# Two moves in the written order of a fused attention and expert kernel: bias copies on ScalarE, a gate clamp on VectorE

## The chip, the cores and the metric

The kernel runs on one core of one Trainium2 chip. The metric is the device time of one execution in microseconds. Before the change three runs gave 176.65, 176.97 and 178.61, with the median 176.97. The profile is one further execution, which took 177.17.

## The reference, cut to what matters

There are 1,024 tokens of width 512 in two sequences. Two modulated layers follow each other on the residual stream:

```
mod = silu(c) @ wmod                       # six rows per sequence: sa ca ga sb cb gb
ga, gb = clamp away from zero: sign * max(|g|, 0.25)
h = layernorm(x) * (1 + ca) + sa
x = x + ga * attention(h)                  # linear attention: sig_q = elu(q)+1; (sig_q M) / (sig_q z); Wo
h = layernorm(x) * (1 + cb) + sb
x = x + gb * ffn(h)                        # h @ base_W + base_b, router softmax, 8 rank-16 experts
```

Only every fourth query head enters, so there are 8 heads of 128. The matrices M and Wo are folded into one per head. The second layer multiplies h by one matrix of 656 columns: 512 of the base, 128 of the experts' first factor, 15 of the router and one of padding. Its bias row `fbias` is added by starting the accumulation from it.

## The kernel before, in words

Products are in split precision: each factor is kept as a rounded part and a rest (`hi` and `lo`), and three matmuls, hi by hi, hi by lo and lo by hi, make one product. The tokens are 8 tiles of 128, four to a sequence. The order of the instructions on each engine is written out by hand, one stream per engine, and semaphores join the streams. No planner moves anything: an instruction behind a waiting one waits too.

**First layer.** The streams walk over 16 units `u`, one for each sequence and head. TensorE computes the queries of a unit (`query`, L933), ScalarE the exponential (`exp_q`, L475 and L477), VectorE the feature map (`sig_q`, L667). Between the units lie other jobs. On VectorE `apply(t)` (L622) normalises tile t for the first norm: tiles 4 and 5 ahead of `sig_q(3)`, tiles 6 and 7 ahead of `sig_q(4)`. TensorE transposes the four normalised tiles behind unit 4 (`ln1_transpose`, L907), as it needs them for the second sequence, whose queries begin with unit 8. `gate_cols(g)` (L657 to L660) reads the transposed modulation row of a gate from PSUM, reduces it, finds the sign, and clamps: four small operations, each waiting for the one before. `gate_cols(0)` stands at the head of unit 4 and `gate_cols(1)` at the head of unit 14. Their result goes through a transpose of TensorE (`gate_transpose`, L896, behind `query(5)`), a copy of ScalarE (L489), and a round trip through memory that SyncE issues. Modulation row 3 may enter that bank (`mod_rows(3)`, L883) only when ScalarE has copied the first gate's. GpSimd meanwhile splits the query weights, then adds the four Wo slices by accumulating DMAs (`wo_add`, L364). Folds of M and Wo (L984) come at units 13 to 15.

**Second layer.** Eight steps `s` follow. In step s TensorE projects tile s through the folded matrices (`project`, L1005), transposes tile s-1 of the second norm (`ln2_transpose`, L918), and does the second layer's product of tile s-2 in two halves of 328 columns (`ffn`, L1021 to L1023; half 1, with the router, goes first), and from step 3 on the experts' second product of tile s-3 (`lora`, L1042). The product accumulates onto a bank that ScalarE has filled with the bias beforehand: `bias_init(t)` is two copies of 128 by 328 from `fbias` into the two PSUM banks of the tile (L523), and `ffn` waits for the semaphore `bias_set`. For tile 0 it waits for the last split of the folded matrices (`mwl_ready`) and for the bias row's load, for tile 1 for the first sequence's eight normalised queries (`qn_ready`).

ScalarE's list in a step before the change is: the rounded copies of two queries in steps 2 and 3 (`q_hi`, L484), `bias_init(s-2)`, `ln2_tile(s-1)` (four modulations L433 and a rounded copy L464), `hw_hi(s-3)` (L509), `ln2_apply(s)` (the norm's scale and shift, L451), and `route_exp(s-2)` (L528). `ln2_apply(s)` waits for GpSimd's three small operations on the statistics (L315, L317, L322). VectorE's list is `attn_out(s)` (L781 and L783), the statistics (L614, L616), the rest parts (`ln2_lo`, L628, and `hw_lo`, L813), in steps 1 and 2 the normalisation of four queries each (`q_norm`, L697), and the router's chain (L788 to L806). GpSimd splits the queries that VectorE has normalised (L349, L351, L358) in steps 1 to 3. `project(4)`, the first tile of the second sequence, waits for these splits in three lots of heads: 0 to 3, 4 and 5, 6 and 7.

Of the kernel before, what the change touches and what calls it, by code (L numbers as in the profile page):

```python
# [57 lines left out]
def build(nc, x_d, c_d, wmod_d, wq_d, bq_d, z_d, wo_d, m_d, fw_d, lb_d, fb_d, map_d, out_d):  # L58
    with ExitStack() as ctx:
# [72 lines left out]
        def ln_tile(n):  # L132

            return sig[1][:, n - 2, :] if n in (2, 3, 6, 7) else hn[:, n % 2, :]
# [275 lines left out]
        def _(act):  # L410
# [19 lines left out]
            def modulate(n, layer, b, k, dst, src):  # L430

                shift, scale = mod1(k, b) if layer == 0 else (mods[:, i, k, b:b + 1] for i in (2, 3))
                return act.activation(dst, src, ACT.Identity, bias=shift, scale=scale)  # L433
# [12 lines left out]
            def ln2_apply(t):  # L446
                if t == 0:
                    act.wait_ge(den_out, 32)
                act.wait_ge(t_done, TILES + t - 1)
                act.wait_ge(shift_ready, t + 1)  # L450
                act.activation(ln_tile(TILES + t), x_sb[:, t, :], ACT.Identity, bias=rs[:, 1, 2, t:t + 1],  # L451
                               scale=rs[:, 1, 1, t:t + 1]).then_inc(hn_ready, 1)

            def ln2_tile(t):
                n = TILES + t
                act.wait_ge(t_done, n + 1)
                act.wait_ge(mods_ready, 4)
                if t >= 2:
                    act.wait_ge(f_done, t - 1)
                for k in range(KC):  # L460
                    ins = modulate(n, 1, t // TPB, k, ps_den[:, k * P:(k + 1) * P], ps_den[:, k * P:(k + 1) * P])
                ins.then_inc(full_ready, 1)
                act.wait_ge(full_ready, n - 1)
                act.activation(h2[:, t % 2, 0, :, :].rearrange("p k t -> p (k t)"), ps_den[:, :],  # L464
                               ACT.Copy).then_inc(hi_ready, 1)
# [13 lines left out]
            def q_hi(n):  # L479
                b, h = divmod(n, HEADS)  # L480
                if h == 0:
                    act.wait_ge(q_done, HEADS * (b + 1))
                act.wait_ge(qn_ready, n + 1)
                act.activation(qhi[b][:, h, :], sig[b][:, h, :], ACT.Copy).then_inc(qh_act, 1)  # L484
# [6 lines left out]
            def den_rows(b):  # L491
                act.wait_ge(den_done, 2 * b + 2)
                if b == 0:
                    act.wait_ge(t_done, TILES)
                act.activation(hn[:, 0, :], ps_den[:, :], ACT.Copy).then_inc(den_sb, 1)
# [9 lines left out]
            def hw_hi(t):  # L505
                act.wait_ge(hwT_done, t + 1)
                if t >= 2:
                    act.wait_ge(l_done, t - 1)
                act.activation(hwT[:, t % 2, 0, :], ps_mod[:, 0:P], ACT.Copy).then_inc(hwh_ready, 1)  # L509

            def bias_init(t):

                if t == 0:
                    act.wait_ge(mwl_ready, HEADS)
                    act.wait_ge(bias_in, 16)
                elif t == 1:
                    act.wait_ge(qn_ready, HEADS)
                elif t == TILES - 2:
                    act.wait_ge(og_ready, TILES)
                else:  # L520
                    act.wait_ge(fg_ready, 2 * (min(t, TILES - 2) - 1))
                for half in (1, 0):
                    act.activation(ffn_bank(t)[half][:, 0:FH], fbias[:, half * FH:(half + 1) * FH],  # L523
                                   ACT.Copy).then_inc(bias_set, 1)

            def route_exp(t):
                act.wait_ge(rmax_ready, t + 1)
                act.activation(sm[:, t % 2, 0, 0:NR], ffn_bank(t)[1][:, FB + ER:FB + ER + NR], ACT.Exp,  # L528
                               bias=sms[:, t % 2, 0, 0:1], accum_out=sms[:, t % 2, 0, 1:2]).then_inc(rexp_ready, 1)
# [32 lines left out]
            for s in range(TILES):  # L562
                if s == 0:
                    den_rows(1)
                if s in (2, 3):
                    q_hi(4 * s)
                    q_hi(4 * s + 2)
                if s >= 2:
                    bias_init(s - 2)
                if s >= 1:  # L570
                    ln2_tile(s - 1)
                if s >= 3:
                    hw_hi(s - 3)
                if s == TILES - 1:
                    bias_init(TILES - 2)
                    route_exp(s - 2)
                ln2_apply(s)
                if 2 <= s < TILES - 1:
                    route_exp(s - 2)
# [10 lines left out]
        def _(dve):  # L590
            steps = [0]

            def step(ins):

                steps[0] += 1
                ins.then_inc(setup, 1)
                dve.wait_ge(setup, steps[0])
# [20 lines left out]
            def apply(t):  # L618
                if t in (4, 5):
                    dve.wait_ge(t_done, t - 3)  # L620
                dve.wait_ge(rstd_ready, min(t // 2 + 1, 3))
                dve.tensor_scalar(ln_tile(t), x_sb[:, t, :], mv[:, 0, t, 0:1], rs[:, 0, 1, t:t + 1],  # L622
                                  ALU.subtract, ALU.mult).then_inc(hn_ready, 1)
# [22 lines left out]
            def mod_finish(i, n):  # L646

                dve.wait_ge(modT_done, {0: 1, 1: 2, 3: 4, 4: 5}[n])
                src = mod_bank([0, 1, 3, 4][i]).rearrange("p (k q r) -> p k r q", k=KC, q=4)[:, :, 0:B, :]
                dst = mods[:, i, :, :]  # L650
                dve.tensor_reduce(dst, src, AX.X, ALU.add).then_inc(mods_ready, 1)

            def gate_cols(g):

                dve.wait_ge(modT_done, 3 * g + 3)
                raw, sign, lim = (gcol[:, i, :, :] for i in range(3))
                step(dve.tensor_reduce(raw, ps_mod[:, :].rearrange("p (k q r) -> p r k q", k=KC, q=4)[:, 0:B, :, :], AX.X, ALU.add))  # L657
                step(dve.tensor_scalar(sign, raw, 0.0, 0.5, ALU.is_ge, ALU.subtract))
                step(dve.scalar_tensor_tensor(out=lim, in0=raw, scalar=4.0, in1=sign, op0=ALU.mult, op1=ALU.mult))
                dve.scalar_tensor_tensor(out=raw, in0=lim, scalar=2.0 * GATE_MIN, in1=sign, op0=ALU.max,  # L660
                                         op1=ALU.mult).then_inc(gcol_ready, 1)
# [42 lines left out]
            def mw_lo(h):  # L704
                dve.wait_ge(mwh_ready, h + 1)
                dve.tensor_tensor(MW[1][:, h, :], ps_fold[h][:, :], MW[0][:, h, :].bitcast(F32), ALU.subtract).then_inc(mwl_ready, 1)
# [28 lines left out]
            for u in range(UNITS):  # L735
                for h in FOLD_STEPS.get(u - 1, ()):
                    mw_lo(h)
                if u in (4, 14):
                    gate_cols(u // 14)
                if u in (9, 12):  # L740
                    mod_finish(u // 3 - 1, u // 3)
                if u in (3, 4):
                    apply(2 * u - 2)
                    apply(2 * u - 1)
                if u == 8:
                    dve.memset(rfull[:, :], 0.0).then_inc(rfull_zero, 1)
                    dve.wait_ge(rfull_zero, 1)
                if u == 9:
                    recip(0)
                if 11 <= u < 15:  # L750
                    q_norm(2 * (u - 11))
                    q_norm(2 * (u - 11) + 1)
                if 12 <= u:
                    q_lo(2 * (u - 12))
                sig_q(u)
                if u == 1:
                    x_stats(6, 7)
                if u == 4:
                    dve.wait_ge(z_in, 16)
                    dve.wait_ge(const, 4)  # L760
                    for a in range(2):
                        dve.tensor_copy(zcol[:, 4 * a:4 * a + 4, a::2],
                                        zin[:, 4 * a:4 * a + 4].unsqueeze(2).broadcast_to([P, 4, 16])).then_inc(zcol_ready, 1)
                for n in LN1_STEPS.get(u, ()):
                    ln1_lo(n)
                if u == 8:
                    dve.wait_ge(map_in, 16)
                    step(dve.tensor_copy(mapf[:, :], mapi[:, :]))
                    for e in range(E):
                        step(dve.tensor_scalar(oneh[:, e, :], mapf[:, :], float(e), SCALING, ALU.is_equal, ALU.mult))  # L770
# [396 lines left out]
```

## Time and profile before

| | |
|---|---|
| median of three runs | 176.97 us |
| the profiled execution | 177.17 us |
| its span, first to last instruction | 175.3 us |
| time of that execution outside the span | 1.87 us |
| TensorE matmul busy | 162.9 us, 93% |
| VectorE, ScalarE, GpSimd busy | 104.4, 78.3, 77.5 us |
| mean granted TensorE clock | 0.994 of full speed |
| the chain that ended last, TensorE's share | 74% |

How to read it: busy time counts what an engine executes. A matmul's end is modelled and overlaps the next one's start, so a gap of TensorE is read from the starts as well as from the idle time. The number in square brackets in a row of the timeline is the engine's idle time just before that group, and behind the arrow stands what ended it.

### The profile page before, as it was taken

The numbers are of one execution on the slowest core, as the hardware profiler recorded it, in microseconds if no ns is written. First come the engines' busy times: TensorE is split into PE (matmuls) and PEld (weight loads), VectorE is DVE, ScalarE is ACT, GpSimd is POOL, SyncE is SP. The second block draws the span as 40 slices with busy tenths as digits, with TensorE's granted clock in tenths as the row PEclk, the third lists the DMA queues.
The fourth block names the chain that finished last, engine by engine and source line by source line (L and its number), as shares of the span: only waits on it lengthen the run. The fifth ranks groups of instructions, "written<-read, shape, count | busy, mean of one in ns | idle before, by whom it ended". The sixth has DMA issues, their size and how long they took to land.

```text
span 175.3 us, 2419 instructions
## 1 busy us (share of the span) xinstructions
PE 162.9 (93%) x842; PEld 125.1 (71%) x842; DVE 104.4 (60%) x256; ACT 78.3 (45%) x165; POOL 77.5 (44%) x99
## 2 busy tenths in 40 slices
PE   6777989889999999999999989999999999999990
PEld 2343648578556876466668869898988989899980
DVE  4824672544575177555605798669664647657683
ACT  3016464409964445646411472662542516347410
POOL 2345779801011146353993269998130222202132
PEclk9999999999999999999999999999999999999997
DMA  4999999999999999301100930000101010100104
GB/s 141 336 369 413 419 414 419 421 295 211 215 256 234 235 250 232 141 11 64 57 4 8 351 127 4 0 0 0 64 2 60 0 60 4 62 0 0 60 0 180
DMA packets 7371, 26.80 MB, mean 153 GB/s; under 512 B 1576, under 2 KB 1848, under 8 KB 5184
## 3 DMA queue, kind: packets, MB, share of 16 engines
q1 hardware_dynamic: 6352, 20.37, 30.3%
q0 software_dynamic: 864, 6.29, 17.3%
q8 instruction: 6, 0.10, 0.2%
q14 instruction: 5, 0.04, 0.1%
q10 hardware_dynamic: 144, 0.00, 0.0%
HBM read 24.52 MB, written 2.14 MB: 152 GB/s over the span
## 4 chain that ended last, share of the span: by engine, by line
PE 74%; DMA 8%; POOL 6%; DVE 5%; issue 2%; ACT 1%; SPq 1%; ACTq 0%; DVEq 0%
PE bank L1005 22%; PE bank L933 18%; PE bank L1021 5%; PE bank L1023 5%; PE bank L1022 5%; DMA ring<-wmod_dram 4%; PE bank L984 4%; DMA ring<-wq_dram 4%; POOL WQ L341 3%; PE bank L883 3%; PE bank L1042 3%; PE bank L947 2%; PE bank L918 2%; POOL WQ L334 1%; PE bank L907 1%
## 5 line engine op out<-in xcount | busy, mean ns | idle before, releaser
L933 PE MATMUL bank<-HT,WQ 128*128 128x512 f32 x192 | 48.8, 401 | 2.3 <-ACT HT L433 1.4
L933 PEld LDWEIGHTS bank<-HT,WQ 128*128 128x128 f32 x192 | 34.7, 188 | 15.2 <-issue 3.9
L433 ACT ACTIVATE bank<-bank,mods 128x128 f32<-128x128 f32 (+1 forms) x38 | 16.3, 478 | 20.7 <-PE bank L918 20.7
L1005 PE MATMUL bank<-MW_hi,ql 128*128 128x512 f32 x64 | 25.0, 391 | 0.0
L667 DVE SCALAR_TENSOR_TENSOR sig<-bank,bqs,et 128x512 f32<-128x512 f32 x16 | 12.0, 750 | 20.9 <-ACT et L477 20.9
L475 ACT ACTIVATE et<-bank,bqs 128x512 f32<-128x512 f32 x16 | 11.0, 685 | 26.6 <-PE bank L933 26.6
L1021 PE MATMUL bank<-WQ,HT 128*128 128x328 f32 x64 | 21.2, 331 | 0.7 <-ACT bank L523 0.7
L1023 PE MATMUL bank<-WQ,HT 128*128 128x328 f32 x64 | 20.0, 313 | 0.0
L315 POOL TENSOR_SCALAR rs<-mv 128x1 f32<-128x1 f32 (+2 forms) x11 | 2.3, 212 | 32.9 <-DVE mv L616 32.7
L395 POOL TENSOR_TENSOR x_sb<-et,x_sb 128x512 f32<-128x512 f32 x7 | 9.0, 1289 | 15.8 <-DVE et L830 15.7
L364 POOL DMA_DIRECT2D wosum<-wo_dram x6 | 5.6, 1002 | 22.4 <-DMA wosum<-wo_dram 22.4
L781 DVE TENSOR_TENSOR et<-bank,gates 128x512 f32<-128x512 f32 x8 | 5.5, 690 | 16.0 <-PE bank L1005 16.0
L1022 PE MATMUL bank<-HT 128*128 128x328 f32 x48 | 15.0, 312 | 0.0
L1005 PEld LDWEIGHTS bank<-MW_hi,ql 128*128 128x128 f32 x64 | 12.0, 188 | 2.6
L451 ACT ACTIVATE hn<-x_sb,rs 128x512 f32<-128x512 f32 x8 | 6.5, 817 | 16.2 <-POOL rs L322 16.2
L1005 PE MATMUL bank<-MW_hi,HT 128*128 128x512 f32 x32 | 13.1, 409 | 0.0
L628 DVE TENSOR_TENSOR HT<-bank,HT 128x512 fp32r<-128x512 f32 x16 | 10.8, 688 | 3.3 <-ACT HT L444 2.2
L1021 PEld LDWEIGHTS bank<-WQ,HT 128*128 128x128 f32 x64 | 12.1, 188 | 1.0 <-issue 0.9
L1005 PE MATMUL bank<-MW_hi,WQ 128*128 128x512 f32 x32 | 12.6, 393 | 0.0
L1005 PE MATMUL bank<-MW_lo,HT 128*128 128x512 f32 x32 | 12.5, 390 | 0.0
L1005 PE MATMUL bank<-MW_lo,WQ 128*128 128x512 f32 x32 | 12.5, 390 | 0.0
L1023 PEld LDWEIGHTS bank<-WQ,HT 128*128 128x128 f32 x64 | 12.0, 188 | 0.0
(133 smaller groups left out, 317.8 us busy)
## 6 DMA issues: line engine op xcount, KB each, us to landing
ring<-wmod_dram SPq DMA_DIRECT2D x6, 1024.0 KB, 9.9
wosum<-wo_dram POOLq DMA_DIRECT2D x6, 1024.0 KB, 11.4
x_sb<-x_dram SPq DMA_DIRECT2D x8, 256.0 KB, 7.1
wosum<-wo_dram SPq DMA_DIRECT2D x2, 1024.0 KB, 11.0
ring<-rscr SPq DMA_DIRECT2D x2, 1024.0 KB, 5.5
out_dram<-x_sb SPq DMA_DIRECT2D x7, 256.0 KB, 2.0
ring<-fw_dram SPq DMA_DIRECT2D x2, 655.0 KB, 15.1
ring<-wq_dram SPq DMA_DIRECT2D x2, 512.0 KB, 9.6
```

What stands on the lines that cost most here:

```text
L395: pool.tensor_tensor(x_sb[:, t, :], et[:, ffn_et(t), :], x_sb[:, t, :], ALU.add).then_inc(res_ready, 1)
L433: return act.activation(dst, src, ACT.Identity, bias=shift, scale=scale)
L451: act.activation(ln_tile(TILES + t), x_sb[:, t, :], ACT.Identity, bias=rs[:, 1, 2, t:t + 1], scale=rs[:, 1, 1, t:t + 1]).then_inc(hn_ready, 1)
L475: act.activation(et[:, u % 2, :], ps_main[u % 2][:, :], ACT.Relu, bias=bqs[:, 2, h:h + 1], scale=-1.0).then_inc(neg_ready, 1)
L628: dve.tensor_tensor(dst[1], full, dst[0].bitcast(F32), ALU.subtract).then_inc(lo_ready, 1)
L667: dve.scalar_tensor_tensor(out=sig[b][:, h, :], in0=ps_main[u % 2][:, :], scalar=bqs[:, 1, h:h + 1], in1=et[:, u % 2, :], op0=ALU.add, op1 ...
L933: ins = pe.matmul(ps_main[u % 2][:, :], WQ[:, w, h, k, :], HT[:, b, half, k, :], start=(half == 0 and k == 0 and w == 0), stop=(half == 1 ...
L984: pe.matmul(ps_fold[h][:, :], mT[:, h, :], wosum[:, h, :], start=True, stop=True).then_inc(mw_done, 1)
L1005: ins = pe.matmul(ps_main[t % 2][:, :], lhs, MW[w][:, h, :], start=(h == 0 and a == 0 and w == 0), stop=(h == HEADS - 1 and a == 1))
L1021: pe.matmul(dst, h2[:, t % 2, 0, k, :], fhi[:, k, cols], start=False, stop=False, skip_group_check=True)
L1022: pe.matmul(dst, h2[:, t % 2, 0, k, :], flo(k)[:, cols], start=False, stop=False, skip_group_check=True)
L1023: ins = pe.matmul(dst, h2[:, t % 2, 1, k, :], fhi[:, k, cols], start=False, stop=(k == KC - 1), skip_group_check=True)
```

## The change

ScalarE's copies of the bias for tiles 0 and 1 no longer stand in steps 2 and 3; all four now stand in step 1, behind `ln2_tile(0)` and ahead of `ln2_apply(1)`. On VectorE `gate_cols(0)` stands behind `apply(6)` and `apply(7)` in place of ahead of them. `gate_cols(1)` is in the same `if`, and has neither `apply` nor `mod_finish` beside it at unit 14, so its place among the executed instructions stays. No instruction is added or removed.

```diff
@@ ScalarE, the loop over steps s @@
-                if s >= 2:
+                if s >= 4:
                     bias_init(s - 2)
                 if s >= 1:
                     ln2_tile(s - 1)
+                if s == 1:
+                    bias_init(0)
+                    bias_init(1)
                 if s >= 3:
                     hw_hi(s - 3)
@@ VectorE, the loop over units u @@
-                if u in (4, 14):
-                    gate_cols(u // 14)
                 if u in (9, 12):
                     mod_finish(u // 3 - 1, u // 3)
                 if u in (3, 4):
                     apply(2 * u - 2)
                     apply(2 * u - 1)
+                if u in (4, 14):
+                    gate_cols(u // 14)
                 if u == 8:
```

## Rows read from the trace of the kernel before

**Rows 1.** The page: span, and each engine's busy time, share and instructions.

```profile
span 175.3 us, 2419 instructions
PE 162.9 (93%) x842; PEld 125.1 (71%) x842; DVE 104.4 (60%) x256; ACT 78.3 (45%) x165; POOL 77.5 (44%) x99
```

**Rows 2.** Chain of waits in order of time, 33 to 37: start, us, what.

```profile
34.75 0.18 DVE gcol L659
```

**Rows 3.** Stretches: their us, busy us of each engine, clock, DMA share, GB/s.

```profile
36.00:102.00 66.00, 66.00 (x314) 45.70 (x313) 35.32 (x74) 32.23 (x57) 26.00 (x29) 1.00 0.66 172
104.10:165.80 61.70, 61.70 (x360) 56.58 (x361) 42.06 (x113) 28.93 (x78) 26.32 (x35) 1.00 0.06 22
```

**Rows 4.** Timeline of all engines, 32.5 to 40: start, us, instruction, [idle before].

```profile
32.56 2.15 POOL L364 DMA_DIRECT2D wosum<-wo_dram  x2
32.71 1.00 DVE L622 TENSOR_SCALAR hn<-x_sb,mv,rs 128x512 f32<-128x512 f32 x2 [3.40 <-POOL rs L317]
...
34.29 0.18 DVE L657 TENSOR_REDUCE gcol<-bank 128x8 f32<-128x32 f32 x1
...
35.03 1.00 DVE L622 TENSOR_SCALAR sig<-x_sb,mv,rs 128x512 f32<-128x512 f32 x2
...
35.62 1.11 PE L907 MATMUL bank<-ident,sig 128*128 128x128 f32 x8 [1.20 <-DVE sig L622]
...
39.33 0.27 PE L896 MATMUL bank<-ident,gcol 128*8 128x128 f32 x1
```

**Rows 5.** Line L364: shortest, median, longest ns, first and last start; landings.

```profile
L364 POOL DMA_DIRECT2D wosum<-wo_dram x6: 858/862/1327, 32.6 to 59.7; - x6
...
DMA to landing us min/median/max: 10.1/11.4/14.5
```

**Rows 6.** Timeline: the fifth Wo issue, and the first folds.

```profile
53.66 0.86 POOL L364 DMA_DIRECT2D wosum<-wo_dram  x1 [4.58 <-DMA wosum<-wo_dram]
...
70.62 1.88 PE L984 MATMUL bank<-wosum,mT 128*128 128x512 f32 x4
```

**Rows 7.** Timeline of ScalarE, 99 to 104.

```profile
99.02 0.60 ACT L464 ACTIVATE HT<-bank 128x512 fp32r<-128x512 f32 x1
101.76 0.82 ACT L451 ACTIVATE hn<-x_sb,rs 128x512 f32<-128x512 f32 x1 [2.14 <-POOL rs L322]
102.48 1.14 ACT L484 ACTIVATE WQ<-sig 128x512 fp32r<-128x512 f32 x2
103.53 0.79 ACT L523 ACTIVATE bank<-fbias 128x328 f32<-128x328 f32 x2
```

**Rows 8.** Timeline of TensorE: transposes and second layer's start, steps 2 and 3.

```profile
102.78 0.60 PE L918 MATMUL bank<-ident,hn 128*128 128x128 f32 x4
104.10 0.39 PE L1021 MATMUL bank<-WQ,HT 128*128 128x328 f32 x1 [0.71 <-ACT bank L523]
...
113.25 0.60 PE L918 MATMUL bank<-ident,hn 128*128 128x128 f32 x4
113.60 0.40 PE L1021 MATMUL bank<-WQ,HT 128*128 128x328 f32 x1
```

**Rows 9.** Timelines of VectorE, GpSimd and TensorE: query splits and project(4).

```profile
103.71 1.29 DVE L783 TENSOR_TENSOR x_sb<-et,x_sb 128x512 f32<-128x512 f32 x1
...
106.99 2.49 DVE L697 TENSOR_TENSOR sig<-sig,ring 128x512 f32<-128x512 f32 x4
...
105.57 1.29 POOL L351 TENSOR_TENSOR ql<-sig,WQ 128x512 fp32r<-128x512 f32 x1
...
119.52 1.30 POOL L351 TENSOR_TENSOR ql<-sig,WQ 128x512 fp32r<-128x512 f32 x1
...
122.28 0.39 PE L1005 MATMUL bank<-MW_hi,WQ 128*128 128x512 f32 x1
```

**Rows 10.** Timelines: VectorE's rest part and the experts' first product, step 3.

```profile
116.20 0.29 DVE L813 TENSOR_TENSOR rrow<-bank,rrow 128x128 fp32r<-128x128 f32 x1
...
117.40 0.31 PE L1042 MATMUL bank<-lb_hi,rrow 128*128 128x328 f32 x1
```

## The prediction

> **What bounds the kernel now.** I read the page first [rows 1]. TensorE is busy for 162.9 of 175.3 us and no other engine comes near. So the time is TensorE's stream plus its gaps, and a saved microsecond on ScalarE or VectorE counts only where TensorE waits for it. I then read stretches [rows 3]. From 36 to 102 TensorE is busy for 66.00 of 66 us, and from 104.1 to 165.8 for 61.70 of 61.7, both at full granted clock. Between these lies one gap, and ahead of 36 there are several. The chain of waits tells which are on the path: the gate's clamp stands on it [rows 2], although a gate is not needed for a long time. The timelines [rows 4, 8] give the two gaps that the change touches:
>
> - TensorE idles for 1.20 us, 34.42 to 35.62, until VectorE has normalised tile 6. VectorE's clamp of the first gate runs from 34.29 to 35.03, straight ahead of that normalisation.
> - TensorE idles for 0.71 us up to 104.10, until ScalarE has copied the first bias half of tile 0. That copy begins at 103.53, behind two query copies at 102.48 [rows 7].
>
> **The clamp, part by part.** Its four instructions occupy VectorE for 35.03 - 34.29 = 0.74 us [rows 4]. With the clamp behind them, the normalisations of tiles 6 and 7 start at 34.29, as they wait for nothing that is not long there: the same GpSimd result let tiles 4 and 5 go at 32.71. The transposes start 0.04 after tile 6 (35.62 against 35.03 + 0.55), so now at 34.88. TensorE is free from 34.42, so it still waits 0.46 us and the whole 0.74 us is gained. I count **0.74**.
>
> What is pushed back: the clamp now ends about where tile 7 ended. `sig_q(4)` behind it starts when it did, since the same instructions stand ahead of it. Its reader, `query(6)`, begins behind the gate's transpose, which moves from 39.33 to 38.59 and is some 2.5 us behind the clamp's end near 36.0. The clamp's cover is therefore `query(5)`; without it, it would cost its 0.74. The second clamp at unit 14 keeps its place: nothing.
>
> Does 0.74 travel to the end? It is a shift of the whole stream, so only work that doesn't shift can stop it: the loads. The fifth Wo issue, for heads 0 to 3, is at 53.66. With the longest landing of that line, 14.5 us, it is in at 68.2 [rows 5, 6]. The first fold moves from 70.62 to 69.9, 1.7 us behind. Weight and ring loads for the queries are further ahead. From 36 to 102 TensorE shows no idle time that a wait could have hidden in, and the small waits of ScalarE and VectorE there are on TensorE itself and shift with it.
>
> **The bias copies.** ScalarE is free from 99.62 (99.02 + 0.60) to 101.76, for 2.14 us, waiting for GpSimd's third statistic [rows 7]. A pair of copies takes 0.79 with one at 0.43, so each further one adds 0.36: four take 0.79 + 2 x 0.36 = 1.51 us and end at 101.1; without any overlap 4 x 0.43 = 1.72, and 101.3. GpSimd releases the norm at 101.67, so the norm of tile 1 at 101.76 is not held. What the copies wait for is old: their semaphores come from folds and normalised queries of the first sequence. They cost **0** on the path; the cover is the idle 2.14 us, of which 0.4 to 0.6 is left.
>
> TensorE's four transposes at 102.78 stay, as they follow the projection and need the norm of tile 1 (ready at 102.58). How soon the second layer could follow is seen one step later, where the bias had been there for long: 113.25 to 113.60, 0.35 us [rows 8]. So it starts at 102.78 + 0.35 = 103.13, not at 104.10. I count **0.97**. It is more than the idle 0.71, as matmuls overlap. The idle time is the lower bound of a fully removed wait, 0.97 the upper one; I take the upper, since it is the same pair of instructions without the wait. The second pair of copies, in step 3, was ahead of its reader already; its removal from there frees ScalarE and gains nothing on the path.
>
> What is late next? TensorE now runs 0.97 us ahead of VectorE and GpSimd, which don't move by themselves:
>
> - `project(4)` needs GpSimd's last query split, done at 119.52 + 1.30 = 120.82, for heads 6 and 7, whose matmuls begin at 122.28 [rows 9]. The slack of 1.46 becomes 0.49. Cost 0.
> - `lora(0)` at 117.40 needs VectorE's rest part, done at 116.49 [rows 10]. The slack of 0.91 becomes -0.06 if VectorE gains nothing, but its input comes from TensorE and ScalarE, both earlier. Cost 0 to 0.1; I take 0.
>
> From step 4 on TensorE has the longest list by far (61.70 of 61.7 us), and the tail behind the last matmul is unchanged.
>
> **Sum.** 0.74 + 0.97 = 1.71 us. The profiled execution took 177.17 with a span of 175.3, so I expect a span near 173.6 and 175.46 with the same 1.87 us outside. It stands 0.20 above the median of the runs; from the median 176.97 the sum gives 175.26, so **175.3**.
>
> **Rivals.**
>
> *The normalisation is held by GpSimd.* The moved normalisation at 34.29 now falls into GpSimd's second Wo issue, which lasts to 34.71 [rows 4]. If it had to wait, it would lose 0.42 and the clamp's part would be 0.32: sum 1.29, time 175.7. Against it: the normalisations at 32.71 and 33.17 ran inside the same pair of issues, 0.15 and 0.6 us behind its start, with the usual 1.00 for two, while an issue was stretched from 0.86 to 1.33 [rows 5]. It was GpSimd that waited. Chance 0.08. The Trainium skill, "SBUF — State Buffer", in the section on the two sides of the memory, says that VectorE (in a two-port mode) and GpSimd share a port pair under an exclusive lock, and that whoever starts first keeps it for the whole instruction. By that rule the normalisation would wait to 34.71 and the sum would be this rival's; the rows so far speak for the short version.
>
> *GpSimd's query splits become the gate.* With the bias pair gone, ScalarE finishes tile 1 about 0.7 us earlier, and VectorE's four query normalisations can start up to 0.5 us ahead of 106.99, inside GpSimd's split of 105.57 to 106.86 [rows 9]. Such overlaps cost something: the residual add at 103.71 took 1.29 beside a split, against 2.49 / 4 = 0.62 for each normalisation. GpSimd's statistics and splits could be pushed back likewise, by one or two such operations, 0.6 to 1.2 us. Past 0.49 it costs TensorE one for one, so up to 0.7: sum 1.0, time 176.0. For it: GpSimd has no gap from there to 120.82. Against it: an operation that VectorE runs earlier also leaves GpSimd alone earlier. Chance 0.13.
>
> *A part does nothing.* A load or an unseen wait stops the clamp's shift, and only the copies' 0.97 is left: 176.0. The 1.7 us of slack at the folds speak against it. Chance 0.05.
>
> *Slower: the four copies hold up the norm of tile 1.* Place: ScalarE between 99.62 and 101.76. The point is 101.9, where the norm would reach TensorE's transposes late (102.58 + 0.2 = 102.78): each copy would have to take 0.57 us in place of 0.43. From there each microsecond costs one, and the query copies and splits behind it shift too. The gains are eaten at 103.6, with 1.0 us a copy. With 1.5 us a copy they end at 105.6, 3.7 late: 177.0 + 3.7 - 1.7 = 179.0. For it is only that four are queued where two were, and each now writes a bank that was last used by other work; no copy in the trace is near 0.57. Chance 0.03.
>
> **Numbers.** Forecast 0.69, the rivals 0.08, 0.13, 0.05 and 0.03, and 0.02 for a gain above the sum. A measurement of this kernel can tell about 1% from no change, 1.77 us. The sum of 1.71 lies just short of it, and the two nearest runs before differ by 0.3 us. So the forecast alone falls on the far side of 1% nearly as often as not, say 0.49 of its cases, 0.34; with the larger gains 0.36. Within 1%: the rest of it and the three partial rivals, 0.61. Slower 0.03. The range goes down to 174.8 (the sum and 0.5 of scatter) and up to 176.3 (the partial rivals' 176.0 and 0.3).
>
> **What would show it.** In the changed kernel's timeline the transposes of tiles 6 and 7 start near 34.9 with 0.46 us of idle time ahead, named after the normalisation; the clamp lies behind it. Four bias copies in a row follow 99.62 less 0.74, that is 98.9, and are done by 100.6. The first matmul of the second layer follows its transposes by 0.35 with no wait for ScalarE. A wait of TensorE for a split at heads 6 and 7 of `project(4)`, or for the rest part ahead of `lora(0)`, would show the second rival; a normalisation that starts at 34.7 the first. I am wrong if either gap has merely moved: a new idle row of TensorE between 36 and 165.

## The result and the profile after

The changed kernel took 174.80 us (six runs, 174.57 to 175.06) against 177.18 for the kernel before (six runs, 176.31 to 178.61): ratio 0.986, interval 0.9825 to 0.9895. It is faster, by more than the 1% within which I had put the likeliest case. Two later timings of the same changed kernel gave 0.991 (0.9864 to 0.9954) and 0.989 (0.9845 to 0.993). All these ratios leave out executions more than 1.5% above the fastest of their kernel, while the mean times further down are taken over all executions; without those the means differ by the same 1.9 us.

The profiled execution of the changed kernel took 174.94 us. First the page, as in [rows 1].

```profile
span 173.1 us, 2419 instructions
PE 163.2 (94%) x842; PEld 125.3 (72%) x842; DVE 103.1 (60%) x256; ACT 78.3 (45%) x165; POOL 77.2 (45%) x99
```

The span is 2.2 us shorter, with the same number of instructions. The timeline of all engines around unit 4 answers [rows 4] (start, us, instruction, idle time before; the line numbers are shifted by three):

```profile
31.99 2.35 POOL L364 DMA_DIRECT2D wosum<-wo_dram  x2
32.14 1.00 DVE L625 TENSOR_SCALAR hn<-x_sb,mv,rs 128x512 f32<-128x512 f32 x2 [3.36 <-POOL rs L317]
32.74 1.11 PE L910 MATMUL bank<-ident,hn 128*128 128x128 f32 x8 [0.21 <-DVE hn L625]
...
33.72 0.99 DVE L625 TENSOR_SCALAR sig<-x_sb,mv,rs 128x512 f32<-128x512 f32 x2
34.31 1.11 PE L910 MATMUL bank<-ident,sig 128*128 128x128 f32 x8 [0.46 <-DVE sig L625]
34.63 0.18 DVE L660 TENSOR_REDUCE gcol<-bank 128x8 f32<-128x32 f32 x1
```

The wait ahead of the transposes of tiles 6 and 7 is 0.46 us, as forecast, in place of 1.20, and the clamp lies behind the normalisations. The normalisations began at 33.72, inside GpSimd's two Wo issues (31.99 to 34.34), and were not held. What was stretched were the issues: together 2.35 us against 2.15 in [rows 4], and the second one, beside the moved normalisations, 1.52 against 1.33.

The timelines of ScalarE and TensorE around the second norm's first tiles answer [rows 7, 8]:

```profile
98.29 1.54 ACT L523 ACTIVATE bank<-fbias 128x328 f32<-128x328 f32 x4
100.11 0.82 ACT L451 ACTIVATE hn<-x_sb,rs 128x512 f32<-128x512 f32 x1 [0.28 <-POOL rs L322]
...
101.58 0.60 PE L921 MATMUL bank<-ident,hn 128*128 128x128 f32 x4
101.94 0.40 PE L1024 MATMUL bank<-WQ,HT 128*128 128x328 f32 x1
```

Four copies take 1.54 us (the sum had 1.51), ScalarE still idles for 0.28 ahead of the norm (the sum had 0.4 to 0.6), and the second layer follows its transposes after 0.36, without a wait.

In the two later profiles of the changed kernel ScalarE does not idle there at all: the norm starts directly behind the copies. This is the first of them (timelines of ScalarE, GpSimd and VectorE):

```profile
98.83 1.54 ACT L523 ACTIVATE bank<-fbias 128x328 f32<-128x328 f32 x4
100.30 0.81 ACT L451 ACTIVATE hn<-x_sb,rs 128x512 f32<-128x512 f32 x1
...
99.77 0.27 POOL L322 TENSOR_SCALAR rs<-mv,rs 128x1 f32<-128x1 f32 x1
...
99.92 2.50 DVE L700 TENSOR_TENSOR sig<-sig,ring 128x512 f32<-128x512 f32 x4 [0.27 <-DMA ring<-rscr]
```

GpSimd's third statistic took 0.27 us here, 0.78 in the first profile and 1.20 before. It stands next to VectorE's four query normalisations, which began 0.15 us behind it here, 0.04 behind it in the first profile and 0.15 ahead of it before. So the copies held the norm back here, by some 0.2 us (100.30 in place of about 100.13), and TensorE did not feel it: its transposes began 1.01 us after the norm was ready (102.12 against 101.11).

The further places that I named as late next, timelines of GpSimd, TensorE and VectorE, answer [rows 9, 10]:

```profile
117.80 1.29 POOL L351 TENSOR_TENSOR ql<-sig,WQ 128x512 fp32r<-128x512 f32 x1
...
120.15 0.39 PE L1008 MATMUL bank<-MW_hi,WQ 128*128 128x512 f32 x1
...
114.30 0.26 DVE L816 TENSOR_TENSOR rrow<-bank,rrow 128x128 fp32r<-128x128 f32 x1
...
115.27 0.31 PE L1045 MATMUL bank<-lb_hi,rrow 128*128 128x328 f32 x1
```

The last split is done at 119.09 (117.80 + 1.29), 1.06 us ahead of heads 6 and 7 (I had 0.49), the rest part at 114.56, 0.71 ahead of `lora(0)` (I had -0.06). VectorE and GpSimd did not stand still when TensorE went ahead; they moved up with it by more than I had allowed.

**Where 2.2 us came from.** The transposes of tile 4 start ahead of everything that was edited: at 33.31 before, at 32.74 after. So 0.57 us of the difference lies ahead of both edits. From there to the first matmul of the second layer the stretch was 104.10 - 33.31 = 70.79 us and is 101.94 - 32.74 = 69.20: 1.59. From that matmul to the end it is 71.2 us in both. I use this stretch below to compare single profiles, since it leaves the start out.

### The profile page after: what moved, and what is told of

Its sections match the earlier page's. It is cut to its first block, busy times and chain, and to the rows that moved or that the text cites. A ratio compares the mean times of both kernels' runs of the same rounds, so it can differ in the third digit from the quotient of the medians.

```text
span 173.1 us, 2419 instructions
## 1 busy us (share of the span) xinstructions
PE 163.2 (94%) x842; PEld 125.3 (72%) x842; DVE 103.1 (60%) x256; ACT 78.3 (45%) x165; POOL 77.2 (45%) x99
## 4 chain that ended last, share of the span: by engine, by line
PE 78%; DMA 8%; POOL 5%; DVE 4%; issue 1%; SPq 1%; ACT 1%; DVEq 0%; ACTq 0%
PE bank L1008 25%; PE bank L936 19%; PE bank L1026 5%; PE bank L1024 5%; PE bank L1025 5%; PE bank L987 4%; DMA ring<-wq_dram 4%; DMA ring<-wmod_dram 4%; POOL WQ L341 3%; PE bank L886 3%; PE bank L1045 3%; PE bank L950 2%; PE bank L921 2%; POOL WQ L334 1%; PE bank L910 1%
## 5 line engine op out<-in xcount | busy, mean ns | idle before, releaser
L315 POOL TENSOR_SCALAR rs<-mv 128x1 f32<-128x1 f32 (+2 forms) x11 | 2.6, 239 | 32.2 <-DVE mv L619 31.9
L364 POOL DMA_DIRECT2D wosum<-wo_dram x6 | 5.8, 1033 | 22.9 <-DMA wosum<-wo_dram 22.9
```

## The experiments

There are two theories about the 0.6 us that lie ahead of both edits and that the sum did not have. **Theory S**: the start scatters from one execution to the next, and the edits are worth the sum of their two waits. **Theory L**: the edited kernels also start faster. The single edits also test the two terms of the sum. Runs with only one execution have a profile and no ratio.

**The kernel before, once more.** No edit.

> The kernel before, unchanged. Theory S (the 0.6 us that the sum missed lies in how fast the first loads came in that execution, and has nothing to do with the change): ratio 1.000 within 0.003; its own first matmul of the modulation rows starts anywhere between 9.6 and 10.2 us, and spans of single runs vary by 0.5 us or more. Theory L (the changed order also makes the start faster, by 0.5 us, through something that the two moved pieces touch): ratio 1.000 too, but this start stays near 10.16 in the profile, and only kernels with an edit have 9.6.

Measured: ratio 0.9989 (0.9945 to 1.0032), twelve runs from 175.76 to 178.95. The stretch was 103.78 - 33.01 = 70.77 us. The first modulation matmul started at 10.12, against 10.16 in the kernel before and 9.63 in the changed one, which both theories allow. The ratio is as expected, the stretch repeats within 0.02 us, and single executions of one kernel differ by 3.2 us.

**The clamp alone.**

```diff
-                if u in (4, 14):
-                    gate_cols(u // 14)
                 ...
                     apply(2 * u - 1)
+                if u in (4, 14):
+                    gate_cols(u // 14)
```

> Only the clamp of the first gate moved behind the normalisations of tiles 6 and 7. By the prediction's step it gives 0.74 us: ratio 0.996 (176.4 against 177.18). Theory L gives up to 1.3 us, ratio 0.993. In the trace: TensorE's wait ahead of the transposes of tiles 6 and 7 goes from 1.20 to 0.46 us, and its wait for the bias of tile 0 stays at 0.71.

Measured: ratio 0.998 (0.995 to 1.0011). The interval holds the expected 0.996 and no change as well, so the trace has to tell. TensorE's timeline:

```profile
33.66 1.11 PE L907 MATMUL bank<-ident,hn 128*128 128x128 f32 x8 [0.16 <-DVE hn L622]
35.23 1.11 PE L907 MATMUL bank<-ident,sig 128*128 128x128 f32 x8 [0.46 <-DVE sig L622]
...
103.65 0.39 PE L1021 MATMUL bank<-WQ,HT 128*128 128x328 f32 x1 [0.64 <-ACT bank L523]
```

The wait is 0.46 and the bias wait is still there. The two groups of transposes start 1.57 us apart, against 2.31 in [rows 4] and the control. That is the 0.74 of the sum. The stretch is 69.99 us (103.65 - 33.66), 0.80 less than before. Theory L's 0.993 lies outside the interval.

**The bias copies alone.**

```diff
-                if s >= 2:
+                if s >= 4:
                     bias_init(s - 2)
                 ...
+                if s == 1:
+                    bias_init(0)
+                    bias_init(1)
```

> Only the bias copies of tiles 0 and 1 moved into step 1. By the prediction's step 0.97 us: ratio 0.9945 (176.2). Theory L up to 1.5 us, ratio 0.9915. In the trace: TensorE's wait of 1.20 us for the normalisation stays, the wait of 0.71 for the bias is gone, and the first matmul of the second layer starts 0.35 behind the transposes.

Measured: ratio 0.9959 (0.9925 to 0.9993). TensorE's timeline:

```profile
33.51 1.11 PE L910 MATMUL bank<-ident,hn 128*128 128x128 f32 x8 [0.50 <-DVE hn L625]
...
103.09 0.60 PE L921 MATMUL bank<-ident,hn 128*128 128x128 f32 x4
103.45 0.40 PE L1024 MATMUL bank<-WQ,HT 128*128 128x328 f32 x1
```

Transposes to first matmul 0.36 us against 1.32 in [rows 8] and 1.24 in the clamp's run: this term is 0.88 to 0.96. The stretch is 69.94 (103.45 - 33.51), 0.85 less. The wait of 1.20 ahead of tiles 6 and 7 is still there. The 0.9915 that Theory L allowed lies outside the interval.

**Both edits, timed twice more.**

> The changed kernel once more. Theory S: the sum of the two parts alone, 1.71 us, ratio 0.9903, when it is timed beside enough runs of the kernel before. Theory L: 0.986 again, more than the sum of the two single edits' gains.

> The changed kernel, timed again. It was 0.986 (0.9825 to 0.9895) of the kernel before in its first timing and 0.991 (0.9864 to 0.9954) in the second. Theory S (the sum of the two waits, 1.6 to 1.7 us, and scatter of the first loads): about 0.991, and the stretch from the transposes of tile 4 to the first matmul of the second layer 69.19 us again while the start of that stretch scatters between 32.2 and 33.6. Theory L (more than the sum): 0.987 or less.

Measured: 0.9909 and 0.9888. The stretches are 102.47 - 33.28 = 69.19 and 101.48 - 32.36 = 69.12 us. In three profiles of the changed kernel the stretch is 69.20, 69.19 and 69.12, in four of the kernel before (with the two controls below) 70.79, 70.77, 70.92 and 70.78. The edits are worth 1.6 to 1.7 us of it. The start of the stretch goes over 32.36, 32.74 and 33.28 in the one kernel. The second timing fell on Theory S's 0.991 (its expectation was 0.9903); the third, 0.989, lies between the theories, and its interval holds both.

**The kernel before, two more looks for its start.** No edit.

> The kernel before, one more look, for where its transposes of tile 4 start. So far: 33.31 and 32.81 in the kernel before, and 32.22 to 33.56 in six kernels with one or both edits and the same start. Theory S: within 32.2 to 33.6, and 70.8 us from there to the first matmul of the second layer. Theory L: never below 32.8.

> The same once more: theory S, start of the transposes of tile 4 within 32.2 to 33.6 and 70.8 us behind them; theory L, 32.8 or later.

Measured: starts 33.17 and 33.31, stretches 70.92 and 70.78 us. (The expectations quote starts read against a zero that was off by up to 0.2 us; the numbers here are those of the timelines.) Both starts fit either theory: the kernel before has now started at 33.01 to 33.31 in four profiles, the kernels with an edit and the same start program at 32.35 to 33.66 in eight. These few profiles don't decide. The spans of the timed executions do better. Behind the start of the stretch the kernel before needs 142.0 us (175.3 - 33.31; 142.0 to 142.1 in its four profiles), the changed one 140.4 (173.1 - 32.74; 140.3 to 140.4 in its three). The spans of all 76 timed executions of the kernel before in these comparisons, its controls among them, go from 173.9 to 177.0 with a mean of 175.12. If each needed 142.0 behind its start, the starts lie between about 31.9 and 35.0 with a mean of 33.1. The 24 of the changed kernel go from 172.6 to 176.1 with a mean of 173.50: starts 32.2 to 35.7, mean 33.1. So the kernel before does start as early as any edited one, the means are the same within some 0.4 us (from the scatter of the two groups), and the spans differ by 1.62 us, which is the stretch. An earlier start by 0.5 us or more, as Theory L has it, does not fit.

**Twice as many copies.** The changed kernel with four more of the same shape, whose results nobody reads. The destination `spare` is shortened here; it lies in SBUF.

```diff
                 for half in (1, 0):
+                    if t < 2:
+                        act.activation(spare, fbias[:, half * FH:(half + 1) * FH], ACT.Copy)
                     act.activation(ffn_bank(t)[half][:, 0:FH], ...
```

> The changed kernel with four more bias copies of the same shape in step 1, into memory that nobody reads (the output stays the reference's). It tests the cover of the moved copies. In the changed kernel four copies start at 98.29, the norm of tile 1 starts at 100.11, is ready at 100.93, and TensorE's transposes follow at 101.58: 0.28 us are left on ScalarE and 0.65 more ahead of TensorE. Eight copies take about 3.0 us, so the norm would start 1.15 late, near 101.25. Theory as in the prediction (cover, then one for one): TensorE waits 1.15 - 0.65 = 0.5 us for that norm, and the stretch from the transposes of tile 4 to the first matmul of the second layer is 0.5 longer than the changed kernel's 69.19. Rival (the query copies and splits behind the norm spread the delay): over 1 us in all, with a wait at heads 6 and 7 of project(4). Rival (copies are hidden in any number): 0.

Measured, one execution of 176.08 us; timelines of ScalarE and TensorE:

```profile
101.17 0.80 ACT L451 ACTIVATE hn<-x_sb,rs 128x512 f32<-128x512 f32 x1
...
102.02 0.66 PE L926 MATMUL bank<-ident,hn 128*128 128x128 f32 x4 [0.34 <-ACT hn L451]
```

The stretch is 102.43 - 32.68 = 69.75 us, 0.55 more than the changed kernel's 69.20, where 0.5 was expected. The transposes' own row grew by 0.06, and 0.41 us lie between them and the first product. This is the mechanism of the rival that ends slower, made real. Counted from the start of the stretch, the norm begins at 68.49 in place of the changed kernel's 67.37, 1.12 late; less the 0.65 us that had lain between the norm and the transposes, 0.47 should reach TensorE, and 0.55 did. So the copies are free until that slack is used up, and this one point fits "one for one" behind it. Four copies leave 0.93 us in all: 0.28 ahead of the norm and 0.65 behind it in the first profile, nothing ahead and 1.01 behind in the second. Even with eight the cost of 0.55 is less than the 0.96 that the move gave. A wait at heads 6 and 7 did not appear: the last split ended at 118.80 + 1.28 = 120.08, and their first matmul began at 120.63.

**The clamp one place further.**

```diff
-                if u in (4, 14):
-                    gate_cols(u // 14)
+                if u == 14:
+                    gate_cols(1)
                 ...
                 sig_q(u)
+                if u == 4:
+                    gate_cols(0)
```

> The changed kernel with the first gate's clamp pushed one place further, behind the feature map of unit 4. Theory: the clamp is off the path once it is behind the normalisations, TensorE's wait ahead of tiles 6 and 7 stays 0.46 us, and the stretch from the transposes of tile 4 to the first matmul of the second layer stays 69.2 us. Rival: the feature map of unit 4, late by the clamp's 0.74, had cost something in the changed kernel; then the stretch is shorter by up to that.

Measured, one execution of 176.47 us: the wait stays 0.46 us (transposes at 33.39 and 34.96), and the stretch is 102.58 - 33.39 = 69.19. Behind the normalisations the clamp is off the path; nothing was paid by `sig_q(4)`.

**The normalisations of all four tiles first.**

```diff
-                if u in (3, 4):
-                    apply(2 * u - 2)
-                    apply(2 * u - 1)
+                if u == 3:
+                    for t in range(4, 8):
+                        apply(t)
```

> The changed kernel with the normalisations of tiles 6 and 7 also ahead of the feature map of unit 3, directly behind tiles 4 and 5. What is left of the wait there, 0.46 us, should go: the stretch from the transposes of tile 4 to the first matmul of the second layer 69.19 - 0.46 = 68.7. Rival: the feature map, now 0.92 later, ends at about 34.9 and holds query(5), which would start near 35.2 without it; then up to 0.3 is given back.

Measured: ratio 0.9871 (0.9799 to 0.9943) from four executions. TensorE's and VectorE's timelines:

```profile
33.30 1.12 PE L910 MATMUL bank<-ident,sig 128*128 128x128 f32 x8
33.64 0.73 DVE L670 SCALAR_TENSOR_TENSOR sig<-bank,bqs,et 128x512 f32<-128x512 f32 x1
...
34.52 2.78 PE L936 MATMUL bank<-HT,WQ 128*128 128x512 f32 x11
```

The wait of 0.46 is gone: the two groups of transposes start 0.95 us apart (32.35 and 33.30) in place of 1.57, which is 0.62. The rival's delay is there too: `query(5)` starts at 34.52, behind the feature map that ends at 34.37, and so 1.22 us after its transposes in place of 0.87 (34.31 to 35.18 in the changed kernel), which gives 0.35 back. The stretch is 101.28 - 32.35 = 68.93, 0.27 less than 69.20, as these two make it.

**GpSimd's statistics ahead of its last weight split**, with the edit above.

```diff
             for h in range(HEADS):
+                if h == HEADS - 1:
+                    rstd(2, 0, TPB, TILES)
                 wq_hi(h)
                 wq_lo(h)
-            rstd(2, 0, TPB, TILES)
```

> As the run before, and GpSimd computes the inverse deviations of tiles 4 to 7 ahead of the last head's weight split in place of behind it, 1.9 us earlier. VectorE idles for 3.4 us there, so it normalises all four tiles before the feature map of unit 3 is due. Both waits of TensorE at these transposes (0.21 and 0.46 us) should go: 0.7 us against the changed kernel, 2.3 against the kernel before, ratio 0.987. Rival: the last head's weights, 1.3 us later, or the first Wo slices hold TensorE further on; then a new wait at query(7) or at the first fold.

Measured: 174.62 us, ratio 0.9848 (0.9791 to 0.9904). The stretch is 101.20 - 32.77 = 68.43 us, and the transposes of tile 4 have no wait ahead of them either. No wait came up at `query(7)` or at the folds. So 0.77 us are gained in the stretch against the changed kernel, 0.70 of it between the two groups of transposes (32.77 and 33.64, 0.87 apart). The wait of 0.21 lay ahead of the stretch and is no part of this: the idle 0.46 alone was worth as much as I had expected of both. By this measure it is the best version here, though the interval of the ratio can't tell it from the changed kernel. Some rows of its timelines were not expected:

```profile
30.39 0.62 POOL L334 TENSOR_SCALAR WQ<-ring 128x512 fp32r<-128x512 f32 x1
30.42 2.30 DVE L626 TENSOR_SCALAR hn<-x_sb,mv,rs 128x512 f32<-128x512 f32 x2 [1.24 <-POOL rs L317]
31.10 1.34 POOL L341 TENSOR_TENSOR WQ<-ring,WQ 128x512 fp32r<-128x512 f32 x1
```

Two normalisations took 2.30 us in place of 1.00, beside two GpSimd operations. The first by itself (a narrower window of the same timeline):

```profile
30.42 0.88 DVE L626 TENSOR_SCALAR hn<-x_sb,mv,rs 128x512 f32<-128x512 f32 x1 [1.24 <-POOL rs L317]
```

The second, at 31.2, took 1.50, the longest of that line. Each began just behind a GpSimd operation, 0.03 and 0.1 us, and each ended 0.28 to 0.29 us after that operation (31.30 against 31.01, 32.72 against 32.44). They are taken up below.

**The first modulation load ahead of the x tiles 2 and 3**, on top of that version.

```diff
             for t in range(TPB):
+                if t == 2:
+                    load("mod0")
                 sp.dma_start(x_sb[:, t, :], x_d[t]).then_inc(x_in[t], 16)
-            load("mod0")
```

> The version with GpSimd's statistics ahead of the last weight split (0.985 so far), and the load of the first modulation matrix issued ahead of the x tiles 2 and 3. It asks what the scatter at the start hangs on. If TensorE's first real work waits for that 1 MB load, as the waits of 0.4 to 1.5 us in the profiles say, the first modulation matmul starts about 1 us earlier, near 8.9, and the time falls by up to 1 us, ratio 0.980. Rival: the x tiles, 1 MB as well, then come late and TensorE waits for their normalisation in its place; no change, 0.985.

Measured: 178.36 us, ratio 1.008 (1.0045 to 1.0115), slower, and by more than the rival allowed. TensorE's waits (who for whom: us in total, times, longest):

```profile
PE bank L912 <- DVE hn L627: 3.8, 1, 3.8
```

VectorE waits for x tile 2, whose load took 6.47 us from its issue in the chain. TensorE then waits 3.84 us for the normalised tile, and its first modulation matmul comes after those transposes, at about 12.3 in place of 10.0. The landings of the first four x tiles took at most 3.7 us in the version it was built on; tiles 2 and 3 now took 6.5 and 6.6. The stretch is 104.94 - 36.54 = 68.40, unchanged; the whole loss lies in the start. So the start hangs on the order and the landing of the first 2 MB of loads, and both orders wait for one of them. What makes the same order land earlier in one execution than in another was not tried and stays open.

The longer normalisations are there again (timelines of VectorE and GpSimd, each in a window of its own):

```profile
33.31 1.51 DVE L627 TENSOR_SCALAR hn<-x_sb,mv,rs 128x512 f32<-128x512 f32 x1
...
33.09 1.45 POOL L342 TENSOR_TENSOR WQ<-ring,WQ 128x512 fp32r<-128x512 f32 x1
```

This one ends at 34.82, 0.28 us after GpSimd's subtraction, and a third, of 1.49 us, ends at 14.62, also 0.28 after the subtraction beside it.

## Why the prediction was right or wrong

**What bounds the kernel**: right. Both waits were on the path. What was taken from them came through to the end, apart from about 0.1 us between unit 5 and step 2 in this pair of profiles (67.16 us before, 67.27 after), for which the sum had nothing. Over the four profiles before and the three after it is 0.05, which is no more than the single ones scatter.

**The clamp, 0.74**: right. The transposes of tiles 6 and 7 start 1.57 us behind those of tile 4 in place of 2.31, alone or with the other edit, and 0.46 is left. Its cover held.

**The bias copies, 0.97**: right, 0.96 in the profile (0.36 in place of 1.32 us). The choice of the upper bound was right too: what a removed wait gives is read from the same pair without the wait. The copies' own cost was 0 for TensorE, and the eight copies showed where that ends. The cover was described only in part, though. I took GpSimd's third statistic to end at 101.67 and left 0.4 to 0.6 us of ScalarE's wait over. It took 0.78 and then 0.27 us in place of 1.20, so 0.28 was left in the first profile and nothing in the other two, where the copies held the norm. What covered them there is the slack of 1.0 us between the norm and the transposes.

**The sum, 1.71**: near. In the stretch it is 1.59 in the pair of profiles, and 1.62 in the mean spans.

**The step that failed is the one from the sum to the times**, under "Numbers". I took the scatter of this kernel from "the two nearest runs", 0.3 us, and put most of the chance within 1%, with 0.61 there and 0.36 beyond. The measured ratio was 0.986. The third of the three runs that I had, 178.61, lay 1.6 us above the other two, and I left it out. An execution's span scatters by some 3 us through its start. The means of the changed kernel's three groups of spans are 172.9, 174.0 and 173.1, and the first six were a favourable group, 0.6 us below the mean of all 24. That part is sampling. The other part is that I held the time outside the span at the 1.87 us of one execution. It is either 1.8 to 2.1 us or 2.3 to 3.1. It was in the lower group in 31 of 76 executions of the kernel before and in 19 of 24 of the changed one, and so 2.33 on average against 2.06, a gain of 0.3 for which the sum had no term. All of the first six of the changed kernel were in it. Why the changed kernel falls into the lower group more often no trace shows, and it stays open. Over all timings the mean of the kernel before is 177.4 (82 runs) and that of the changed kernel 175.6 (24 runs): 1.9 us, 1.1%. So the change is on the far side of 1%, by a little: 0.986 and 0.989 say so, 0.991 lies just on the near side, and only the first interval leaves 0.99 out. The forecast time of 175.3 lay 0.5 above the measured 174.8, which is where the range ended. That distance is the favourable group's: the mean of all 24 is 175.6.

**The rival that GpSimd holds the normalisation** did not happen in the changed kernel: it started at 33.72, during the issues, and took its usual time. I had judged it from the rows of the DMA issues, and for those the judgement was right. Against GpSimd's arithmetic the judgement would have failed: in the version with the statistics ahead, VectorE's pair took 2.30 us. The Trainium skill, "SBUF — State Buffer", in the section on the two sides of the memory, has the exclusive lock in which whoever starts first, GpSimd or VectorE in a two-port mode, keeps the port pair for the whole instruction. By that rule the issues would have held the normalisation and did not; beside the weight splits the trace agrees with it, as four normalisations of 0.88 to 1.51 us ended 0.28 to 0.29 us after the GpSimd operation that had begun first.

**The rival of the query splits** did not happen: the slack there is 1.06 and not 0.49. ScalarE finished tile 1 earlier, VectorE's four normalisations started at 104.96 without a gap behind the rest part, and GpSimd's third statistic of tile 2 (L322) took 0.82 us in place of 1.33, although it ran beside them. **A part does nothing**: neither, as the single edits show. **Slower**: only with eight copies did the norm come late for TensorE, and then it cost 0.55.

## What to carry to other kernels

A wait that hides behind an in-order engine is priced twice: by its idle time, and by the distance of the same two instructions at a place where the wait is absent; the second was right here, and again in the last versions, where an idle 0.46 us was worth 0.62 and 0.70 between the same two groups of transposes. The cover of a moved piece is the whole slack up to the busiest engine's need, as the wait in front of it can shrink when the piece that ends it, here a GpSimd operation of 0.27 to 1.20 us, gets faster. Work that nobody needs soon goes behind the work on which the busiest engine waits, or into a gap longer than itself. Where executions scatter at the start, compare profiles over a stretch that begins behind it: that repeated within 0.15 us where the median of the changed kernel moved by 1.2 us from one group of runs to the next.

## What the runs showed of the hardware

- The same kernel's span went from 173.9 to 177.0 us over 76 executions, while a stretch of 70.8 us in the middle repeated within 0.15 us over four profiles. What varied lies in the first 33 us, in whose chain of waits stand two loads of 7.07 and 6.83 us.
- A VectorE normalisation from SBUF to SBUF on 128 by 512, with its scalars in columns, took 0.54 us alone and beside GpSimd's DMA issues. The second of the two issues took 1.52 us beside two of them, where it took 1.33 before the move. The four issues that stand alone took 0.86 [rows 5]; no run has the first two without a normalisation beside them, so how much of the 1.33 is owed to that is not shown. Where GpSimd's split of a weight had begun 0.03 to 0.2 us earlier, it took 0.88 us beside the rounding of 0.62, and 1.50 and 1.51 beside the subtractions of 1.34 and 1.45, and it ended 0.28 to 0.29 us after them. One that began 0.05 us ahead of such a rounding took 0.95 all the same.
- A GpSimd operation on 128 by 1 (L322 of tile 1) took 0.27 us when VectorE's products of two SBUF tensors began 0.08 us or more behind it, 0.78 to 0.80 when they began 0.04 to 0.06 behind it, and 1.13 to 1.29 when they had begun 0.05 to 0.2 ahead of it.
- Putting a 1 MB load ahead of two 256 KB loads let these take 6.5 and 6.6 us from issue to landing in place of at most 3.7; the transposes of tile 4 started 3.8 us later than in the version it was built on.
